# Bank waits under the condition of their instruction, half of the probability copies on VectorE, and a new order of all engines' lists

### Which function is being tuned?

```
x = x + 0.5 * F(layernorm(x))        # F: two layers of
                                     #   windowed attention (8 heads of 64, window 64, rotary,
                                     #   l2-normalised q and k), then layernorm and a gated GELU block
x = x + S(layernorm(x))              # S: rmsnorm, a linear scan over 32 states,
                                     #   rmsnorm, a gated SiLU block
x = x + 0.5 * F(layernorm(x))        # the same weights again

# attention of one head, query i, keys j in its own window and the one before:
p = softmax(mask(8 * q_i . k_j));  o_i = sum_j p_ij v_j
```

### What was edited?

Three things change. The waits for a bank that belong to a call on a unit stand under that unit's condition. `copy_probs` becomes `copy_low` on ScalarE and `copy_high` on VectorE, each with a semaphore of its own. And the tables of banks and the order of the calls in all five lists are new.

```diff
-        B_P = (1, 5, 2, 5, 1, 3, 5, 2)
+        B_P = (0, 3, 6, 0, 1, 6, 3, 7)
-        B_T = ((2, 5), (2, 4), (3, 1), (2, 6))
+        B_T = ((4, 4), (4, 6), (7, 5), (3, 4))
...
             # TensorE, values_out
                     if p == 0:
-                        pe.wait_ge(probs_copied, 2 * TILES * g + 2 * m + 1)
+                        pe.wait_ge(low_copied, TILES * g + m + 1)
                     if p == PAIRS // 2:
-                        pe.wait_ge(probs_copied, 2 * TILES * g + 2 * m + 2)
+                        pe.wait_ge(high_copied, TILES * g + m + 1)
...
             # TensorE, step(k): one place of before
-                if item(k - 4):
-                    pe.wait_ge(swap_done, 8 * (k - 4) + 4)
-                ssm_value(k - 11, 1)
-                if item(k - 5):
-                    pe.wait_ge(probs_copied, 8 * (k - 5) + 1)
-                if item(k - 4):
-                    pe.wait_ge(swap_done, 8 * (k - 4) + 3)
-                if of_unit(k - 11):
-                    pe.wait_ge(S["silu"], 3 * (k - 11) + 1)
-                turn_probs(k - 5, 1, 0)
             # and the same calls in the new list
+                if of_unit(k - 10):
+                    if item(k - 5):
+                        pe.wait_ge(gelu_done, 3 * (k - 5) + 3)
+                ssm_value(k - 10, 1)
...
+                if item(k - 4):
+                    pe.wait_ge(high_copied, 4 * (k - 4) + 1)
+                turn_probs(k - 4, 1, 0)
...
             # ScalarE
-            def copy_probs(g, m, half):
+            def copy_low(g, m):
                 if not item(g):
                     return
-                act.wait_ge(probs_turned, 2 * TILES * g + 2 * m + half + 1)
+                act.wait_ge(probs_turned, 2 * TILES * g + 2 * m + 1)
                 if g or m >= 2:
                     act.wait_ge(o_ready, TILES * g + m - 1)
-                nc.scalar.activation(prT[:, m % 2, half * HALF:(half + 1) * HALF, :], bank(B_T[m][half]), ACT.Copy).then_inc(probs_copied, 1)
+                nc.scalar.activation(prT[:, m % 2, 0:HALF, :], bank(B_T[m][0]), ACT.Copy).then_inc(low_copied, 1)
...
             # VectorE
+            def copy_high(g, m):
+                if not item(g):
+                    return
+                dve.wait_ge(probs_turned, 2 * TILES * g + 2 * m + 2)
+                if g or m >= 2:
+                    dve.wait_ge(o_ready, TILES * g + m - 1)
+                nc.vector.tensor_copy(prT[:, m % 2, HALF:, :].rearrange("p h t -> p (h t)"), bank(B_T[m][1])).then_inc(high_copied, 1)
...
             # VectorE, step(k), new, in part
+                copy_high(k - 5, 0)
+                ssm_scale(k - 11, "u", "yr", S_NW)
+                cosine(k - 4, 2)
+                invert_sums(k - 5, 2, 0)
+                swap(k - 4, 2)
+                cosine(k - 4, 3)
+                ssm_scan(k - 11)
+                swap(k - 4, 3)
+                invert_sums(k - 5, 2, 1)
+                copy_high(k - 5, 1)
...
```

More of the change, by code:

```diff
@@ L80, in bank @@
             return psum[:, i, :]
-        B_IN_TURN = 7
-        B_IN_CENT = 4
-        B_IN_VAR = 2
-        B_P = (1, 5, 2, 5, 1, 3, 5, 2)
[L86 to L91, removed]
-        B_T = ((2, 5), (2, 4), (3, 1), (2, 6))
[L93 to L100, removed]
-        B_S_VAR = 3
[L102 to L108, removed]
+        B_IN_TURN = 3
+        B_IN_CENT = 2
+        B_IN_VAR = 0
+        B_P = (0, 3, 6, 0, 1, 6, 3, 7)
+        B_KSUM = 6
+        B_SPREAD = (7, 3, 4, 0)
+        B_QSUM = 3
+        B_QTURN = 3
+        B_V = (3, 4, 5, 4)
+        B_SCORE = ((7, 5), (0, 6), (7, 1), (7, 1))
+        B_T = ((4, 4), (4, 6), (7, 5), (3, 4))
+        B_PV = (0, 4, 1, 3)
+        B_WO = 5
+        B_CENT = 2
+        B_VAR = 1
+        B_G = (5, 2, 1)
+        B_U = (0, 4, 0)
+        B_W2 = 2
+        B_S_CENT = 2
+        B_S_VAR = 3
+        B_S_YMS = 4
+        B_S_BU = 7
+        B_S_Y = 7
+        B_S_XMS = 2
+        B_S_GATE = (2, 5, 0)
+        B_S_VAL = (0, 1, 3)
+        B_S_DOWN = 1
         B_S_CENT2 = 6
-        B_S_VAR2 = 4
-        B_FIN = 1
+        B_S_VAR2 = 2
+        B_FIN = 6
         X = sb("X", [D, TOKENS])
@@ L341, in step @@
             def step(k):
-                store(k - 19)
[L343 to L350, removed]
+                if 1 < k < ITEMS + 1 and (k - 1) % UNITS == 0:
+                    load_qk((k - 1) // UNITS)
+                if 1 < k < ITEMS + 1 and (k - 1) % UNITS == 0:
+                    load_v((k - 1) // UNITS)
+                load_values(k - 3)
+                if 1 < k < ITEMS + 1 and (k - 1) % UNITS == 0:
+                    load_1((k - 1) // UNITS)
+                load_input(k - 1)
+                store(k - 19)
             for k in range(STEPS):
@@ new lines, in step @@
+                if of_unit(k - 11):
+                    if item(k - 4):
+                        pe.wait_ge(swap_done, 8 * (k - 4) + 7)
+                ssm_value(k - 11, 2)
+                if item(k - 6):
+                    pe.wait_ge(gelu_done, 3 * (k - 6) + 2)
+                if of_unit(k - 11):
+                    pe.wait_ge(S["silu"], 3 * (k - 11) + 1)
+                down(k - 6, 0)
+                if of_unit(k - 11):
+                    if of_unit(k - 11):
+                        pe.wait_ge(S["gated"], 3 * (k - 11) + 1)
@@ new lines, in step @@
+                ssm_gate(k - 11, 2)
+                if of_unit(k - 11):
+                    if of_unit(k - 11):
+                        pe.wait_ge(S["gated"], 3 * (k - 11) + 2)
+                ssm_down(k - 11, 0)
+                if item(k - 6):
+                    pe.wait_ge(gelu_done, 3 * (k - 6) + 1)
+                if item(k - 5):
+                    pe.wait_ge(shift_ready, 4 * (k - 5) + 1)
+                if of_unit(k - 11):
+                    pe.wait_ge(S["silu"], 3 * (k - 11) + 2)
@@ new lines, in step @@
+                turn_probs(k - 5, 2, 1)
+                ssm_down(k - 11, 1)
+                if of_unit(k - 1):
+                    if item(k - 4):
+                        pe.wait_ge(swap_done, 8 * (k - 4) + 7)
+                    if of_unit(k - 2):
+                        pe.wait_ge(in_copied, k - 1)
+                in_turn(k - 1)
+                if item(k - 6):
+                    pe.wait_ge(gated_done, 3 * (k - 6) + 1)
+                if of_unit(k - 11):
+                    pe.wait_ge(S["silu"], 3 * (k - 11) + 3)
@@ new lines, in step @@
+                up(k - 6, 2)
+                ssm_down(k - 11, 2)
+                down(k - 6, 1)
+                if item(k - 6):
+                    pe.wait_ge(o_copied, 4 * (k - 6) + 4)
+                if item(k - 4):
+                    pe.wait_ge(swap_done, 8 * (k - 4) + 7)
+                if of_unit(k - 11):
+                    pe.wait_ge(S["gated"], 3 * (k - 11) + 3)
+                turn_probs(k - 5, 3, 0)
+                down(k - 6, 2)
+                if of_unit(k - 11):
+                    if item(k - 4):
+                        pe.wait_ge(k_ln, k - 3)
@@ new lines, in step @@
+                ssm_product(k - 11, "cent2", "x2", B_S_CENT2, center_w)
+                if item(k - 6):
+                    pe.wait_ge(gated_done, 3 * (k - 6) + 2)
+                if item(k - 6):
+                    pe.wait_ge(gated_done, 3 * (k - 6) + 3)
+                if item(k - 5):
+                    pe.wait_ge(low_copied, 4 * (k - 5) + 4)
+                if item(k - 4):
+                    pe.wait_ge(swap_done, 8 * (k - 4) + 8)
+                if item(k - 4):
+                    pe.wait_ge(v_copied, 4 * (k - 4) + 2)
@@ L592, in step @@
+                if of_unit(k - 1):
+                    pe.wait_ge(in_copied, k)
+                if of_unit(k - 2):
+                    pe.wait_ge(in_ln, k - 1)
+                spread_k(k - 4)
                 if of_unit(k - 11):
-                    pe.wait_ge(S["xln"], k - 10)
-                values_out(k - 5, 0)
+                    if item(k - 6):
+                        pe.wait_ge(x_done, k - 5)
+                ssm_product(k - 11, "var2", "sq2", B_S_VAR2, mean_w, s_sq[:])
                 if item(k - 6):
-                    pe.wait_ge(f_ln, k - 5)
@@ L597, in step @@
-                if item(k - 5):
-                    pe.wait_ge(shift_ready, 4 * (k - 5) + 3)
+                    pe.wait_ge(gelu_done, 3 * (k - 6) + 3)
+                if item(k - 4):
+                    pe.wait_ge(swap_done, 8 * (k - 4) + 5)
+                if of_unit(k - 11):
+                    pe.wait_ge(S["out"], k - 10)
+                values_out(k - 5, 2)
+                if item(k - 5):
+                    pe.wait_ge(high_copied, 4 * (k - 5) + 3)
+                values_in(k - 4, 2)
@@ new lines, in step @@
+                if of_unit(k - 1):
+                    if of_unit(k - 2):
+                        pe.wait_ge(in_ready, k - 1)
+                    if of_unit(k - 2):
+                        pe.wait_ge(in_sq, k - 1)
+                in_center(k - 1)
+                if item(k - 4):
```

(295 more changed lines are left out.)

400 lines of the change are left out of this document (51 added, 349 removed).

### What did one profiled run look like?

How to read it: one execution, slowest core, us unless ns; L and a number is a source line. 1 busy time by engine, 2 the same in 40 slices (tenths; PEclk the granted TensorE clock), 3 DMA queues, 4 the chain that set the end, 5 groups by cost and what they waited for, 6 DMA issues and landing times.

```text
span 781.7 us, 19444 instructions
## 1 busy us (share of the span) xinstructions
PE 693.2 (89%) x6408; PEld 445.2 (57%) x6408; DVE 531.1 (68%) x1849; ACT 591.8 (76%) x1690; POOL 552.7 (71%) x464
## 2 busy tenths in 40 slices
PE   4567798989898989999999999998989898989765
PEld 1225566656565656556556565565657565666533
DVE  3256586868777686867859769686777767686513
ACT  3245797887878787888978978878787878787841
POOL 3295988698968895777765758669986889595300
PEclk9987999999999999999999999999999999999987
DMA  7202030302020301111001020130202020100200
GB/s 199 67 0 56 1 83 1 87 2 57 0 56 1 83 2 28 29 32 43 1 15 42 0 42 15 31 98 2 56 1 56 1 56 1 42 2 6 51 14 28
DMA packets 16050, 27.15 MB, mean 35 GB/s; under 512 B 2312, under 2 KB 9936, under 8 KB 14928
## 3 DMA queue, kind: packets, MB, share of 16 engines
q1 hardware_dynamic: 15952, 25.90, 13.4%
HBM read 8.08 MB, written 1.05 MB: 12 GB/s over the span
## 4 chain that ended last, share of the span: by engine, by line
PE 60%; DVE 19%; issue 12%; POOL 4%; ACT 3%; DMA 0%; DVEq 0%; SPq 0%; POOLq 0%; ACTq 0%
DVE sc L1255 8%; PE psum L250 7%; PE psum L461 6%; PE psum L251 6%; PE psum L252 6%; PE psum L529 6%; PE psum L477 4%; PE psum L451 4%; PE psum L490 4%; PE psum L536 3%; DVE t_swap L1226 3%; PE psum L406 2%; DVE t_cos L1218 2%; POOL t_sin L1540 2%; DVE ha_hi L1308 2%
## 5 line engine op out<-in xcount | busy, mean ns | idle before, releaser
L1540 POOL TENSOR_TENSOR t_sin<-t_swap,rope_l 128x512 f32<-128x512 f32 x128 | 164.4, 1284 | 62.7 <-DVE t_swap L1226 61.6
L1013 ACT ACTIVATE pr<-sc,shift 128x128 f32<-128x128 f32 x512 | 198.3, 395 | 4.7 <-DVE shift L1255 3.4
L1565 POOL TENSOR_TENSOR pr<-pr,r_sum 128x512 f32<-128x512 f32 x128 | 133.5, 1044 | 78.5 <-DVE r_sum L1266 77.8
L1255 DVE CUSTOM_DVE_ANT_0 sc<-psum,mask,neg_rq 128x128 f32<-128x128 f32 x512 | 141.8, 346 | 47.5 <-PE psum L451 47.1
L1023 ACT ACTIVATE prT<-psum 128x512 f32<-128x512 f32 x128 | 74.2, 590 | 64.9 <-PE psum L461 64.2
L1218 DVE TENSOR_TENSOR t_cos<-psum,rope_l 128x512 f32<-128x512 f32 x128 | 86.8, 678 | 44.7 <-ACT sq L961 38.9
L461 PE MATMUL psum<-ident,pr 128*128 128x128 f32 x512 | 79.5, 290 | 31.5 <-DVE t_swap L1226 25.8
L461 PEld LDWEIGHTS psum<-ident,pr 128*128 128x128 f32 x512 | 64.2, 149 | 70.3 <-issue 36.6
L1013 ACT ACTIVATION_READ_ACCUMULATOR pr<-sc,shift 128x1 f32 x512 | 99.6, 195 | 0.0
L1226 DVE STREAM_SHUFFLE t_swap<-psum 128x512 f32<-128x512 f32 x128 | 93.8, 733 | 0.0
L1557 POOL TENSOR_TENSOR q_sb<-t_cos,t_sin 128x512 f32<-128x512 f32 x64 | 84.1, 1324 | 5.2 <-PE psum L451 2.7
(11 more groups left out here) (128 smaller groups left out, 1438.6 us busy)
## 6 DMA issues: line engine op xcount, KB each, us to landing
v_a<-v_b SPq DMA_DIRECT2D x16, 512.0 KB, 4.5
v_a<-v_b SPq DMA_DIRECT2D x16, 256.0 KB, 5.3
w_qk<-in_w_qk SPq DMA_DIRECT2D x4, 512.0 KB, 4.1
H<-XS SPq DMA_DIRECT2D x16, 128.0 KB, 4.0
H<-XS SPq DMA_DIRECT2D x16, 127.5 KB, 3.4
w<-in_w SPq DMA_DIRECT2D x4, 341.0 KB, 4.4
X<-in_x SPq DMA_DIRECT2D x4, 256.0 KB, 4.9
w_v<-in_w_v SPq DMA_DIRECT2D x4, 256.0 KB, 5.7
```

What stands on the lines that cost most here:

```text
L1013: e = nc.scalar.activation(pr[:, m % 2, i, :], sc[:, m % 2, i, :], ACT.Exp, bias=shift[:, m % 2, i:i + 1], scale=-1.0, accum_out=p_sum[:, ...
L1255: op = nc.vector.tensor_tensor_reduce(sc[:, m % 2, i, :], psum[:, B_SCORE[m][h], p * 128:(p + 1) * 128], mask[:, m % 2, :], neg_rq[:, m, p ...
L1540: nc.gpsimd.tensor_tensor(seq_view(t_sin[:, c % 2, :]), seq_view(t_swap[:, c % 2, :]), rope_l[:, layer_of(g), t:t + 1, :].to_broadcast([12 ...
L1565: nc.gpsimd.tensor_tensor(p, p, r_sum[:, m % 2, heads].unsqueeze(2).to_broadcast([128, HALF, 128]), ALU.mult)\
```

### What were the times without the change?

| | |
|---|---|
| median of 3 | 785.38 us (784.2 to 787.87) |
| profiled execution, its own time | 783.57 us |
| its span in the profile | 781.7 us |
| TensorE (PE) busy | 693.2 us (89%) |
| VectorE (DVE) busy | 531.1 us (68%) |
| ScalarE (ACT) busy | 591.8 us (76%) |
| GpSimd (POOL) busy | 552.7 us (71%) |
| chain that ended last, by engine | PE 60%, DVE 19%, issue 12%, POOL 4%, ACT 3% |

### Did it help?

Faster: a run takes 5.4% less time than it did.

The changed kernel takes 744.17 us (median of 4, 741.11 to 745.37) where the kernel before took 785.55 us in the same session; the ratio is 0.9464, with a 95% interval of 0.9426 to 0.9503. The profiled execution has a span of 739.3 us, 42.4 us less than before.

What follows compares the result with a forecast made beforehand. The prediction took TensorE to bound the kernel: 785.4 us less 25.8 for the wait before the transposes, less 3 for the slow start behind it, plus 8 for small waits, gave about 765 us, range 750 to 786.

Steps and rivals of the forecast that it cites:

- TensorE sets the time: Whole kernel: no other engine comes near the span; TensorE idles 41.6 us from 60 to 720 us, winnable besides the ends.
- The 25.8 us ahead of the transposes: Plain items: TensorE waits 2.58 us each for the fourth shuffle, needed only by an absent state-space product; 25.8 us go.
- The sum: Whole kernel: 785.4 - 25.8 - 3 + 8, about 765 us.
- the slow start behind it: Transposes behind the removed wait: their slowness, about 0.9 us in some items, goes too; counted as 3 us.
- 8 given back in small waits: TensorE in the new order: several shuffles and squares land within 0.5 us of need, costing about 8 us.
- The copies cost VectorE 43 us and it has room: 64 copies move from ScalarE: 38 us less there, 43 us more on VectorE, which was busy 87.86 of 120 us.
- the strongest for the other side: VectorE, with copies in its list, delivers shuffles and maxima late: 3.5 us per item, about 800 us; slower had chance 0.14.

### Why was the prediction wrong?

The main cause of the gain is the one that the prediction had picked: TensorE no longer stands at waits that belong to calls which emit nothing. With nothing but the conditions on the state-space, input and output calls (the unit calls) put into the old order, the kernel went from 785.55 to 749.85 us; with the conditions on all calls, to 740.02 us, level with the changed kernel's 744.17. In the changed kernel the conditions are one of two ways to the same end: without them it takes 759.30 us, as its order already avoids a part of these waits (15.6 us for the shuffles, at another place, where 25.8 us stood). The prediction failed in its sum, which held a single wait and put the start at nothing.

**TensorE sets the time, and only its gaps and the two ends can be won.** Right in the main. Of the 42.4 us by which the span fell, 35.1 us are idle time of TensorE (88.5 to 53.4 us) and 7.3 us its busy time (693.2 to 685.9). From 60 to 720 us its idle time fell from 41.6 to 21.6 us.

**The 25.8 us ahead of the transposes are a wait for a bank on behalf of an absent state-space product.** Right. In the old order with the conditions on the unit calls alone, 0.60 us of 2.58 are left in a plain item (one without state-space calls beside it), at a projection that does need the shuffle, and the item went from 40.4 to 37.5 us. The profile cannot name the absent product; it puts the wait on the next instruction that runs, here the transposes. The Trainium skill, page "Perfetto Trace Analysis", section "Per-instruction lifecycle: what the profiler-reported window actually captures", says that the time an instruction stands at a semaphore lies outside the window that the profiler reports for it. The trace agrees: the 2.58 us are in no instruction's own time, only in the idle time before the next one, and the code had to say whose wait it was.

**The sum: 25.8 for that wait, 3 for the slow start behind it, 8 given back in small waits, 20 us in all.** This step failed. The sum held one wait of one stretch and put the two ends at nothing. It left out the start, where the same fault sat ahead of item calls: 2.32 us before each of three turns of the input (TensorE transposes each unit of it), put down by the profile to "issue" and so passed over. In the changed kernel the first item comes to its last product 13.2 us earlier; with the conditions on all calls in the old order 14.9 us earlier (128.7 - 113.8), with those on the unit calls alone 4.0 us. So the old order could have won its start by conditions alone. The changed kernel puts no conditions on item calls, but in its order their waits no longer hold up the second and the third turn, and the fourth stands behind the first projection:

```profile
12.13 1.06 PE L365 MATMUL psum<-ident,X 128*128 128x128 f32 x4
...
17.47 0.60 PE L365 MATMUL psum<-ident,X 128*128 128x128 f32 x4
...
20.48 0.80 PE L250 MATMUL psum<-H_hi,w_qk_lo 128*128 128x512 f32 x1
```

The second and third turn start at 12.13 and 17.47 us with no idle time ahead (none stands there without its conditions either), before at 14.58 and 23.63 us, and the first projection at 20.48 us, before at 33.42 us. With the input calls of the changed kernel put one step earlier, so that the third unit is normalised and the fourth turned ahead of the first projection as before, that projection starts at 26.58 us and the time is 749.21 us. So the later place of these calls is worth 6.1 of the 12.9 us at the first projection and 4.1 of the 13.2 us at the first item's last product. Without its conditions the changed kernel comes to that product 4.4 us later (119.9 against 115.5 us). These two may overlap, and the rest of the 13.2 us was not taken apart.

**The middle alone.** From the first item's last product to the last item's the changed kernel needs 27.7 us less, against about 21 in the sum. There was a second wait of the kind that I had not counted. Before, TensorE waits for the scaled keys on behalf of an absent state-space product, and the profile shows it ahead of the value projections (us in total, times, longest):

```profile
PE psum L250 <- DVE k_sb L1234: 6.9, 12, 1.8
```

It is gone from there in the old order with the conditions on the unit calls, and in the changed kernel. And TensorE's busy time on the same 6408 matrix products fell by 7.3 us over the whole span where I had counted 3. The mean granted clock was 0.983 instead of 0.967, but busy time and clock do not go together throughout: with the conditions on all calls in the old order the products took 682.2 us at 0.979. The small waits that I gave back have about the size, but not the cause that I gave. They name neither shuffles nor squares but GpSimd's results:

```profile
PE psum L250 <- POOL ha_lo L1577: 6.6, 10, 0.9
PE psum L461 <- POOL pr L1570: 5.5, 7, 2.4
```

The first is for the low part of the normalised input, the second for the scaled probabilities. The second is no cost of the new order, as it is 8.5 us in the old order with the conditions on the unit calls alone.

**The copies cost VectorE 43 us and it has room.** The size was right: 64 copies of 0.688 us, VectorE's busy time up from 531.1 to 574.8 us. That it has room was half the truth. At four places of VectorE's old list, with the conditions on the unit calls, they took all the gain of the conditions away (789.27 us against 749.85), in about the way named as the strongest for the other side: VectorE stands at the copies, and shuffles come late. That way was also priced too low: 3.5 us in each of 16 items are 56 us where 25.8 stood, so about 816 us and not 800. In the new order nothing of that size is seen; there it is ScalarE that has no room, 771.88 us with the copies put back into its list. Taken together, copies and new order left the stretch from the first to the last item as it is in the old order with the conditions on the unit calls or on all calls, 616.8 against 616.1 and 616.7 us.

What stays open is how the order and the copies would share a gain if each were laid out afresh without the other; only the places named above were tried. The new order without the conditions took 759.3 us, about 26 us less than before, and the conditions in the old order 740.02 us. So the two gains overlap and cannot be added. Whether the changed kernel would gain more with the conditions on its item calls too was not tried.

### What carries over to other kernels?

In a software pipeline written as one list with calls that may emit nothing, look for waits that stand outside the call's own condition: they are made in every step, and the profile shows them under the next instruction or as "issue". Put them under the condition before touching the order; here that alone was worth all of the gain, at the start as well as in the steady stretch. Moving work to the engine with the lower busy share is no gain by the share alone: what stands behind a call in an engine's list waits with it, as behind the copies at which VectorE stood for 46.1 us, so the place of the moved call decides. Here four copies per item cost 39 us at the places tried in VectorE's old list, and 28 us at those tried in ScalarE's new one.

### What did the runs show of the hardware that was not expected?

ScalarE makes 64 copies fewer, 36.3 us by their group (74.2 - 37.9), but its busy time fell by only 18.0 us (591.8 to 573.8). A part of the difference is overlap. In the kernel before, a copy (L1023) starts before the instruction ahead of it has ended, and the next starts before the copy has ended:

```profile
213.78 0.62 ACT L977 ACTIVATE rk_rows<-rk_rows 128x512 f32<-128x512 f32 x1
214.30 0.58 ACT L1023 ACTIVATE prT<-psum 128x512 f32<-128x512 f32 x1
214.77 0.39 ACT L1013 ACTIVATE pr<-sc,shift 128x128 f32<-128x128 f32 x1
```

The busy times of the page count time that two instructions share once, and not with the whole length of each, as the note under the table of the kernel before has it: the groups of ScalarE add up to 709.8 us there, its busy time is 591.8 us. By the two traces the copies cover 59.7 us before and 29.0 us after that no other instruction of ScalarE covers, so the move freed 30.6 us. The new order also changes more often between ScalarE's functions: the loads of its function tables in the lists went from 39 to 47, at 1.283 us each, which takes 10.3 us back. The two lines, before and after:

```profile
L919 ACT ACT_TABLE_LOAD x39 | 50.0, 1283 | 0.7
```

```profile
L916 ACT ACT_TABLE_LOAD x47 | 60.3, 1283 | 0.8
```
